# Placing the four score matmul sets of a slot in two pairs in place of one per quarter

### Which function is being tuned?

```python
xn = _layernorm(x, axis=-1)
q, k, v = heads of xn @ wq, xn @ wk, xn @ wv      # 32, 8 and 8 heads of 16
q, k = _apply_rope(q, cos, sin), _apply_rope(k, cos, sin)
scores = jnp.einsum('bhqd,bhkd->bhqk', q, k) / HEAD_DIM ** 0.5
scores = jnp.where(causal[None, None], scores, -jnp.inf)
probs = jax.nn.softmax(scores, axis=-1)
s = einsum('bhqk,bhkd->bhqd', probs, v) @ wo
g = _silu(xn @ (weight * scale_weight[:, None]).T + bias)
x = x + s * g
```

### Which lines change?

In `slot_ops`, the places of the four score sets of a slot go from -0.01, 0.24, 0.49, 0.74 to -0.01, -0.01, 0.49, 0.49. All other operations keep their places. The bank model reads the new order.

```diff
 def slot_ops(z):
 
     long = FILL[z][:1] + ([("PV", z - LAG)] if z >= LAG else []) + FILL[z][1:]
-    placed = [(h / R - 0.01, ("ST", z, h)) for h in range(R)]
+    placed = [(h // 2 * 2 / R - 0.01, ("ST", z, h)) for h in range(R)]
```

### What did one profiled run look like?

The page is one execution under the profiler, slowest core; times in us unless marked ns, Lnnn a source line. Parts: engine busy times, 40 slices in busy tenths (PEclk is TensorE's granted clock), DMA queues, the critical chain, the costliest instruction groups (busy, mean ns, idle before and its releaser), DMA issues.

```text
span 324.0 us, 13595 instructions; the slowest of 8 cores (319.8 to 324.0 us)
## 1 busy us (share of the span) xinstructions
PE 309.5 (96%) x5943; PEld 179.5 (55%) x5943; DVE 250.9 (77%) x457; ACT 197.1 (61%) x436; POOL 126.9 (39%) x200
## 2 busy tenths in 40 slices
PE   6899988999999999999999999999999999999994
PEld 6866435586657855544545565565554555534440
DVE  4678789568898778989998868869999999921135
ACT  2114044645667557557784864866969787798950
POOL 5302878257466876442122123213122121224243
PEclk9999999999999999999999999999999999999999
DMA  7985793752033421721102002003020200000003
GB/s 181 314 275 132 159 189 60 210 119 50 24 76 96 92 51 36 193 74 46 43 4 54 35 3 88 35 2 86 4 54 3 57 3 4 4 4 0 4 2 130
DMA packets 15776, 24.26 MB, mean 75 GB/s; under 512 B 3566, under 2 KB 9574, under 8 KB 15590
## 3 DMA queue, kind: packets, MB, share of 16 engines
q1 hardware_dynamic: 14758, 22.22, 26.5%
q10 hardware_dynamic: 960, 1.18, 1.2%
HBM read 17.16 MB, written 6.03 MB: 72 GB/s over the span
## 4 chain that ended last, share of the span: by engine, by line
PE 75%; DVE 8%; DMA 6%; ACT 5%; issue 3%; SPq 2%; POOL 0%; DVEq 0%; ACTq 0%
PE pp L719 24%; PE st L719 19%; PE o_ps L894 16%; PE pp L826 7%; DVE mp L926 4%; ACT probs L1159 4%; PE pp L724 2%; PE pp L765 2%; DMA bias_bc<-bias 2%; DMA w_qk<-wqk 2%; PE pp L831 2%; DMA k_parts<-parts 1%; PE pp L849 1%; PE pp L889 1%; DMA q_stack<-m_rows 1%
## 5 line engine op out<-in xcount | busy, mean ns | idle before, releaser
L1159 ACT ACTIVATE probs<-st 128x512 f32<-128x512 f32 (+3 forms) x384 | 168.3, 495 | 76.5 <-PE st L719 74.8
L926 DVE TENSOR_REDUCE mp<-pp 128x1 f32<-128x512 f32 (+3 forms) x297 | 180.2, 651 | 29.1 <-PE pp L831 18.7
L719 PE MATMUL st<-q_stack,k_stack 99*32 99x512 bf16 (+3 forms) x1536 | 134.2, 327 | 1.9 <-ACT probs L1159 1.1
L1244 POOL TENSOR_SCALAR_AFFINE_SELECT probs<-probs 128x512 f32<-128x512 f32 x64 | 40.8, 638 | 108.8 <-ACT probs L1159 108.8
L719 PEld LDWEIGHTS st<-q_stack,k_stack 99*32 99x32 bf16 x1536 | 55.6, 96 | 42.6 <-ACT probs L1159 24.9
L894 PE MATMUL o_ps<-probs,v_ones 128*32 128x512 f32 (+3 forms) x704 | 75.6, 483 | 0.7 <-issue 0.7
L826 PE MATMUL pp<-k_stack,q_stack 96*32 96x352 bf16 (+11 forms) x916 | 67.3, 275 | 0.8 <-DVE mp L926 0.5
L719 PE MATMUL pp<-k_stack,q_stack 96*32 96x512 bf16 x512 | 52.4, 381 | 0.5
L831 PE MATMUL pp<-k_stack,q_stack 128*32 128x128 bf16 (+2 forms) x976 | 52.1, 200 | 0.3 <-issue 0.3
L826 PEld LDWEIGHTS pp<-k_stack,q_stack 96*32 96x32 bf16 x916 | 33.2, 96 | 25.0 <-issue 9.7
L831 PEld LDWEIGHTS pp<-k_stack,q_stack 128*32 128x32 bf16 x976 | 32.7, 97 | 17.4 <-issue 13.5
(11 more groups left out here) (91 smaller groups left out, 272.3 us busy)
## 6 DMA issues: line engine op xcount, KB each, us to landing
q_stack<-q_parts SPq DMA_DIRECT2D x15, 192.0 KB, 3.4
q_parts<-parts SPq DMA_DIRECT2D x9, 256.0 KB, 3.2
x_t<-x SPq DMA_DIRECT2D x8, 256.0 KB, 6.1
out<-x_t SPq DMA_DIRECT2D x8, 256.0 KB, 2.1
q_stack<-q_parts SPq DMA_DIRECT2D x15, 128.0 KB, 3.3
w_qk<-wqk SPq DMA_DIRECT2D x5, 256.0 KB, 8.8
cos_sin<-rope_q SPq DMA_DIRECT2D x2, 512.0 KB, 7.5
w_f<-wf SPq DMA_DIRECT2D x1, 1024.0 KB, 11.8
```

The lines of the kernel that those rows point to most:

```text
L719: mm = nc.tensor.matmul(to[j:j + 32, :], stationary[:, j:j + 32], moving, start=start, stop=stop)
L926: nc.vector.tensor_reduce(mp[:, n % 2, h:h + heads, column], got[:, 0:heads * width].rearrange("p (h k) -> p h k", h=heads), AX.X, ALU.max ...
L1159: nc.scalar.activation(probs[:, z % PBUF, h, 0:n], st[:, unit % ST_BANKS, 0:n], ACT.Exp).then_inc(exp_done, 1)
L1244: nc.gpsimd.affine_select(out=probs[:, z % PBUF, :, 0:P], in_=probs[:, z % PBUF, :, 0:P], pattern=[[0, R], [1, P]], compare_op=ALU.is_ge, ...
```

### How long did it take before?

| what | value |
|---|---|
| median of 3 runs | 328.13 us (327.33 to 329.19) |
| profiled execution, span of the slowest core | 324.0 us (cores: 319.8 to 324.0) |
| TensorE matmul busy | 309.5 us (96%) |
| VectorE busy | 250.9 us (77%) |
| ScalarE busy | 197.1 us (61%) |
| GpSimd busy | 126.9 us (39%) |
| granted TensorE clock, mean by core | 0.992 to 1.000 |
| chain that ended last, by engine | PE 75%, DVE 8%, DMA 6%, ACT 5% |

### What was predicted before the run?

The prediction took TensorE as the bound, busy 29.80 of 30 us mid-kernel. A 4 us loss at second sets less 1 to 2 us given back was taken as about 2 us: 328.1 + 2 = 330.0 us, range 326.0 to 334.0.

### Faster or slower?

The edit cost 2.2% of the run time.

The changed kernel takes 335.6 us (median of 4 runs), the kernel before 328.1 us: ratio 1.0217, 95% interval 1.0168 to 1.0267, so about 7.1 us slower. The profiled execution spans 332.9 us on its slowest core (328.4 to 332.9), before 324.0 us. The granted clock is the same: 0.987 to 1.000 by core, before 0.992 to 1.000.

What follows compares the result with a forecast made beforehand.

Steps and rivals of the forecast that it cites:

- No instruction is added, and sets next to each other cost what they did: Score matmuls on TensorE: instruction count unchanged, back-to-back sets of four strips still start 0.22 us apart.
- The second set of a pair waits for an exponential that is now nearer: Three score banks: the second of a pair waits for a set sent half a slot earlier, not three quarters.
- the balance of distance and need: Second set of a pair: about 1.35 us available against about 0.9 us needed, so a punctual ScalarE still makes it.
- 40 slots that lose 0.1 us each: Second set of a pair: 40 of the 80 slots with maxima lose 0.1 us more, 4 us.
- The distance: Second set of a pair: its awaited set was sent half a slot earlier, about 1.35 us, before the change about 2.0 us.
- The need: Score set to finished exponential: 0.22 us of the set, some latency and 0.53 us of exponential, about 0.9 us.
- A side job of ScalarE uses up what is left: On ScalarE, a copy of sums or similar, estimated 0.6 us, uses the remaining 0.45 us; the wait falls on TensorE.
- About 0.2 us of a wait is hidden under the set before: TensorE's waits for ScalarE: about 0.2 us of each is hidden under the preceding set, citing the case at 248.05.
- 1 to 2 us given back at the first set of a pair: First score set of a pair gets a whole slot of slack, giving back 1 to 2 us.
- The maxima pieces that come together cost little: Pieces of the row maxima come two at a time, which costs VectorE's banks little.
- The strongest way to the other side: ScalarE runs a pair's exponentials without gaps; present waits shrink 3 us, time 325.5 us; faster by over 0.5% given 0.22.

### Why the prediction fell short

The forecast was slower, by a wait of the score sets for ScalarE's exponentials, but only 330.0 us, with a range up to 334.0; measured were 335.6 us. The direction and the kind of wait hold. The size was about a fourth of the real one (1.9 of 7.1 us), and the condition under which the wait arises was wrong: it comes with a ScalarE that is on time, too.

- "No instruction is added, and sets next to each other cost what they did." Right: score matmuls 326 ns on average against 327, exponentials 496 against 495; the clock is the same.
- "The second set of a pair waits for an exponential that is now nearer." Right for the fourth set (second of the middle pair), wrong for the second set. TensorE's delay before the fourth set grew from 0.64 to 10.36 us a core; before the second set it fell from 0.98 to 0.55 us. With only the first pair kept, the kernel took 326.9 us, ratio 0.999 to the kernel before; with only the middle pair kept 335.2 us, ratio 1.024. The loss comes with the middle pair.
- The step that failed is the balance of distance and need: the set waited for is sent "half a slot earlier, about 1.35 us", the answer needs "about 0.9 us", "so a punctual ScalarE still makes it". Both figures are wrong in the slots that matter. The term that rests on them, 40 slots that lose 0.1 us each, 4 us in all, measured 9.7 us. (The sum, 4 less 1 to 2, comes to 2 to 3 us, of which 2 was taken.)
- The distance: a place of 0.49 in a slot is a place in the order, not in time. The weighting of values by probabilities, some 0.86 us of TensorE's time, is one operation. In a slot that holds a projection chunk, the chunk stands in the first half and the weighting behind the middle pair, and the middle pair comes 1.51 us (median) after the first and hardly ever waits. In the 39 slots without a chunk the weighting stands at 0.5, right behind the middle pair, and at most two pieces of row maxima stand ahead of it: the middle pair comes 0.65 us after the first, so that its second set is due at 0.87 us; it starts at 1.15 us. On every core all 39 of these slots have the fourth set's weights loaded right at the release, against 5 of the 57 others, and they hold 9.3 of the 10.4 us. That the forecast also spoke of 40 slots is chance: it meant half of the 80 slots with row maxima. With the middle pair taken out of just the 39 slots the delay before the fourth set fell to 1.35 us a core and the kernel took 328.5 us, ratio about 1.006 from few runs.
- The need: it was put together from a set's 0.22 us, some latency and 0.53 us of an exponential, which are distances between starts in a full stream. From the start of the head's scores to the end of its exponential it is 1.10 us (median): a score matmul of 512 columns lasts 0.38 us, the exponential starts 0.50 to 0.56 us after the first of them and lasts 0.6 us. For the matmul, the Trainium skill, "TensorE: Matmul & The Clock Gate", section "Single matmul latency", gives (398 + N) / 2.4 ns at the higher clock, 379 ns for 512 columns; the trace has 376 to 382 ns, at a granted clock of 1.00. For exponentials in a row, the Trainium skill, "ScalarE: Activation LUTs", section "What ACT_TABLE_LOAD costs", says that activations that follow each other overlap by about 93 ns; the trace agrees roughly, with 0.60 us for one and 2.07 us for four in a row, an overlap of 0.11 us.
- "A side job of ScalarE uses up what is left." Real, but the smaller part, and the only one that the forecast counted on. In ten of the 44 waits of the fourth set in a core, a side job (a copy of the value sums in seven of them) stood one or two operations before the exponential of head 0; they hold about 2.8 of the 10.4 us. The other 7.5 us fall on waits without one. Cutting ScalarE's work in head 1 alone, which takes its busy time in exponentials from 165 to 148 us, left the kernel at ratio 1.024; the same cut in head 0, whose exponential the fourth set waits for, brought it to 1.007.
- "About 0.2 us of a wait is hidden under the set before", read from one wait at 248.05 us. There the weight load waited 0.32 us and 0.20 us was left idle, so 0.12 us was hidden in that case:

```profile
248.05 0.10 PEld L719 LDWEIGHTS st<-q_stack,k_stack 99*32 99x32 bf16 x4 [0.32 <-ACT probs L1159]
```

- "1 to 2 us given back at the first set of a pair." Right: the delays before the third set, the first of the middle pair, fell by 1.4 us.
- "The maxima pieces that come together cost little." Right: 6.1 us of delay before them against 6.2. Nor did the assignment of pieces to PSUM banks matter, which the new order changed for 223 of 360 pieces: with the old assignment and the new order the ratio was 1.0225; with only the first pair, which brings the new assignment, 0.999; with only the middle pair, which keeps the old one, 1.024.
- The strongest way to the other side, ScalarE running ahead without gaps, did not come: it waited 84.6 us for scores in place of 74.8.

The main cause of the measured outcome: in the 39 slots without a projection chunk the fourth score set is due 0.87 us after the first, and the exponential it has to wait for is there only after 1.10 us. Together with the waits behind ScalarE's side jobs (2.8 us) this delays TensorE, which is busy for 94% of the span, by 9.7 us a core more than before at the fourth set. At the second and third sets 1.8 us are saved, and slots and tail take 7.5 us longer.

### What carries over to other kernels?

A place in a program order is not a time: before moving work by fractions of a slot, add up the durations of what stands between the producer and its consumer, slot type by slot type, since one long operation on the other side of the new place decides it. For a buffer that rotates, compare the shortest such distance, not the mean, with the latency of the round trip (start of the write to end of the read), not with the rates of the two engines. If a wait appears, shorten the work that it waits for and, as a control, equal work beside it: only then is a load told from a latency.

### What did the runs show of the hardware?

A round trip through one PSUM bank, from the first score matmul of 512 columns to the end of its exponential, takes 1.10 to 1.15 us where ScalarE is free, while sets can follow each other every 0.22 us and exponentials every 0.49 us. The weights of the set that waits went in 0.05 us after the exponential's end. Three banks in rotation were therefore too few where a set was due 0.87 us after the first write to its bank. A new assignment of 223 of 360 pieces to PSUM banks, with the order the same, made no difference that these runs can show (ratio 1.0225 against 1.0217, each with an interval of half a per cent to either side).
